# Last stage of a graph layer: the node tiles after the first three in two lots of 3 and 4, each carried through to the first FFN layer

**Profile.** The page is one execution under the profiler, slowest core; times in us unless marked ns, Lnnn a source line. Parts: engine busy times, 40 slices in busy tenths (PEclk is TensorE's granted clock), DMA queues, the critical chain, the costliest instruction groups (busy, mean ns, idle before and its releaser), DMA issues. The chain is left out here.

```text
span 1039.7 us, 17826 instructions
## 1 busy us (share of the span) xinstructions
PE 987.0 (95%) x6733; PEld 752.3 (72%) x6733; DVE 863.3 (83%) x1224; ACT 483.9 (47%) x785; POOL 245.4 (24%) x341
## 2 busy tenths in 40 slices
PE   5999999989999999988998998999978999999897
PEld 4567666656666666688998998544448999999773
DVE  4989889615699996789899991799999999999835
ACT  1112222325466567855675773311115766666360
POOL 3020202014236873632111110011002222111023
PEclk9999999989999999999999998999988999999979
DMA  8302201025253110569999983576519999996003
GB/s 274 100 21 82 61 21 41 26 82 204 97 170 104 46 45 8 140 143 234 264 217 215 253 184 82 165 168 147 149 38 243 213 198 194 209 254 143 1 1 99
DMA packets 44496, 138.70 MB, mean 133 GB/s; under 512 B 7153, under 2 KB 12705, under 8 KB 41626
## 3 DMA queue, kind: packets, MB, share of 16 engines
q0 software_dynamic: 15952, 63.60, 30.1%
q1 hardware_dynamic: 25684, 68.73, 21.3%
q10 hardware_dynamic: 2794, 5.50, 1.5%
HBM read 66.81 MB, written 19.81 MB: 83 GB/s over the span
## 5 line engine op out<-in xcount | busy, mean ns | idle before, releaser
L1518 PE MATMUL p_sums<-h,work 125*125 (+1 forms) x1300 | 148.3, 276 | 4.5 <-ACT work L1465 4.5
L1518 PE MATMUL p_sums<-h,counts_then_work 125*125 (+1 forms) x1300 | 147.7, 275 | 4.4 <-ACT counts_then_work L1465 4.4
L1518 PEld LDWEIGHTS p_sums<-h,work 125*125 125x125 f32 x1300 | 147.1, 190 | 4.8 <-issue 4.8
L1518 PEld LDWEIGHTS p_sums<-h,counts_then_work 125*125 125x125 f32 x1300 | 146.4, 189 | 4.6 <-issue 4.6
L984 ACT ACTIVATE relu_scores<-p_scores 125x500 f32<-125x500 f32 x200 | 102.9, 593 | 79.7 <-PE p_scores L1133 79.6
L1465 ACT ACTIVATE counts_then_work<-counts_then_work,a_src_times_slope 125x1250 f32<-125x1250 f32 x80 | 106.6, 1337 | 68.9 <-DMA counts_then_work<-weights_then_logs 38.5
L1465 ACT ACTIVATE work<-work,a_src_times_slope 125x1250 f32<-125x1250 f32 x79 | 102.9, 1336 | 54.2 <-DVE work L1355 29.3
L1350 DVE SCALAR_TENSOR_TENSOR counts_then_work<-weights_then_shift_rows,a_src_times_rest 128x1250 f32<-128x1250 f32 x80 | 118.4, 1512 | 1.6 <-PE p_sums L1518 1.4
L1350 DVE SCALAR_TENSOR_TENSOR work<-weights_then_shift_rows,a_src_times_rest 128x1250 f32<-128x1250 f32 x76 | 112.6, 1515 | 6.7 <-PEq L813 3.1
L1147 PE MATMUL p_heads<-relu_scores,v 125*64 125x250 f32 x800 | 95.3, 380 | 0.0
L1043 DVE CUSTOM_DVE_ANT_0 weights_then_logs<-weights_then_logs 125x1250 bf16<-125x1250 f32 x40 | 62.3, 1557 | 25.4 <-ACT weights_then_logs L966 22.4
(11 more groups left out here) (328 smaller groups left out, 1492.2 us busy)
## 6 DMA issues: line engine op xcount, KB each, us to landing
counts_then_work<-weights_then_logs POOLq DMA_DIRECT2D x48, 625.0 KB, 8.6
weights_then_shift_rows<-shift_rows SPq DMA_DIRECT2D x16, 1250.0 KB, 7.5
work<-weights_then_logs POOLq DMA_DIRECT2D x31, 625.0 KB, 8.3
weights_then_logs<-a_src_rows SPq DMA_DIRECT2D x8, 625.0 KB, 14.5
h_rows<-weights_then_logs SPq DMA_DIRECT2D x10, 451.5 KB
counts_then_work<-a_src_rows SPq DMA_DIRECT2D x7, 625.0 KB, 3.8
h<-h_rows SPq DMA_DIRECT2D x3, 1128.8 KB
weights_x<-in_L_mix_w_qkv ACTq DMA_DIRECT2D x3, 1024.0 KB, 16.2
```

Source lines behind the costliest of these rows:

```text
L1518: last = pe.matmul(p_o[i][d // PB][0:R, d % PB * OW:(d % PB + 1) * OW], p[j][0:R, d * R:(d + 1) * R], values, start=j == 0 and d % PB == 0 ...
```

**Starting point.**

| | us |
|---|---|
| median of 3 runs | 1035.17 (1030.39 to 1039.35) |
| profiled execution: its own time | 1041.44 |
| profiled execution: span | 1039.7 |
| TensorE busy | 987.0 (95% of the span) |
| first instruction of VectorE in the last stage | 968.64 |
| first transpose of the last stage | 968.63 |
| first statistics of the seven tiles done, their bias begins | 976.99 |
| end of the last product with w2 | 1034.37 |

**Task.**

```python
x = x + log_softmax(gnn_out) + mix_out
hs = layernorm(x)
logits = hs @ router_w.T                       # [1250, 64]
probs, idx = top_k(softmax(logits), 2)
# position of each (token, k) inside its expert; kept if pos < 512
h = gelu(hs @ w1.T + b1, approximate=False)    # [1250, 256]
y = h @ w2.T + b2                              # [1250, 512]
out = x + sum_k(where(keep, probs, 0)) * y
```

**Modification.** The groups become (0..2), (3..5), (6..9). VectorE treats the second and the third group as lots of their own: sum, statistics, inverse root and normalise for three tiles, then for four. TensorE makes transposes, router and hidden layer of a group before it turns to the next; the positions come after all three layers, and the 30 unread transposes are gone. The last layer's second half uses the logits' bank, and waits until ScalarE has read the logits.

```diff
--- before.py
+++ after.py
@@ -1979,8 +1979,10 @@
 
     T, D, KC, N, NE, F = s.T, s.D, s.KC, s.N, s.NE, s.F
     KF = F // 128
-    GROUPS = ((0, 3), (3, 7), (7, T))
+    GROUPS = ((0, 3), (3, 6), (6, T))
     NG = len(GROUPS)
+    STARTS = [t0 for t0, _ in GROUPS]
+    assert 2 * NG == 6
     LOT = GROUPS[0][1]
     EARLY = GROUPS[1][1]
     RING = f.RING
@@ -2017,8 +2019,7 @@
 
         def h_bank(g, k):
             t0, t1 = GROUPS[g]
-            w = (t1 - t0) * R
-            return p_h[(2 * g + k) % len(p_h)][:, 0:w]
+            return (p_h + [p_l])[KF * g + k][:, 0:(t1 - t0) * R]
 
         (last_out, last_inv_ready, exps_done, logs_ready, lse_ready, xT_done, xT_out, l_done, logits_out,
          h_done, h_out, top_ready, probs_ready, chosen, pos_done, y_done, y_out, fin_ready, consts, x1_ready, chain, pool_chain) = (
@@ -2076,8 +2077,8 @@
 
             def hidden(g, m):
                 t0, t1 = GROUPS[g]
-                if 2 * g + m == len(p_h):
-                    pe.wait_ge(h_out, 1)
+                if KF * g + m == len(p_h):
+                    pe.wait_ge(logits_out, NG)
                 for k in range(KC):
                     last = pe.matmul(h_bank(g, m), f.w1T[:, k, m * 128:(m + 1) * 128], xT[:, k, t0 * R:t1 * R],
                                      start=k == 0, stop=k == KC - 1)
@@ -2087,7 +2088,7 @@
             def product(t):
                 if t >= RING:
                     pe.wait_ge(y_out, t - RING + 1)
-                pe.wait_ge(h_out, 1 if t == 0 else 2 if t < RING - 1 else NG)
+                pe.wait_ge(h_out, 1 if t == 0 else 2 if t < GROUPS[1][1] else NG)
                 for m in range(KF):
                     last = pe.matmul(p_h[RESULT_BANKS[t % RING]][0:R, :], hT[:, m, t * R:(t + 1) * R], f.w2T[:, m, :], start=m == 0, stop=m == KF - 1)
                 last.then_inc(y_done, 1)
@@ -2107,29 +2108,21 @@
                                          skip_group_check=True)
                 last.then_inc(pos_done, 1)
 
-            for t in range(*GROUPS[0]):
-                turn(t)
-            router(0)
-            for m in range(KF):
-                hidden(0, m)
-            keep_clock(pe, p_h[2 + KF - 1], ident, 30)
-            for g in range(1, NG):
+            for g in range(NG):
                 for t in range(*GROUPS[g]):
                     turn(t)
                 router(g)
-            for m in range(KF):
-                hidden(1, m)
+                for m in range(KF):
+                    hidden(g, m)
             positions()
-            for m in range(KF):
-                hidden(2, m)
             for t in range(T):
                 product(t)
 
         @block.scalar
         def _(act):
             def exp(t):
-                if t in (0, LOT):
-                    act.wait_ge(neg_ready, 2 if t else 1)
+                if t in STARTS:
+                    act.wait_ge(neg_ready, STARTS.index(t) + 1)
                 if t:
                     act.wait_ge(exps_done, t)
                 act.activation(junk, x1[:, t, :], ACT.Exp, bias=ls_neg[:, t:t + 1], accum_out=ls_sums[:, t:t + 1])\
@@ -2182,22 +2175,24 @@
         def _(dve):
             link = Chain(dve, chain)
 
-            def second_lot():
-                own, part = slice(f.early, D), slice(0, f.early)
+            def last_totals():
                 link(dve.tensor_scalar(last_total[:, :], last_raw[:, :, s.C2], 1e-16, None, ALU.add))
                 link(dve.reciprocal(last_inv[:, :], last_total[:, :]))
                 dve.sem_inc(last_inv_ready, 1)
-                for t in range(LOT, T):
+
+            def later_lot(t0, t1):
+                own, part = slice(f.early, D), slice(0, f.early)
+                for t in range(t0, t1):
                     last = dve.tensor_tensor(mix[:, t, part], mix[:, t, part], x1[:, t, part], ALU.add)
                 link(last)
-                for t in range(LOT, T):
+                for t in range(t0, t1):
                     last = dve.bn_stats(f.stat[:, t, 0, :], mix[:, t, part])
                 link(last)
-                dve.wait_ge(last_out, T - LOT)
-                new = x1[:, LOT:T, own]
-                link(dve.tensor_tensor(new, new, f.gnn_bias[:, None, own].to_broadcast([R, T - LOT, D - f.early]), ALU.add))
-                f.row_statistics(dve, link, LOT, T)
-                for t in range(LOT, T):
+                dve.wait_ge(last_out, t1 - LOT)
+                new = x1[:, t0:t1, own]
+                link(dve.tensor_tensor(new, new, f.gnn_bias[:, None, own].to_broadcast([R, t1 - t0, D - f.early]), ALU.add))
+                f.row_statistics(dve, link, t0, t1)
+                for t in range(t0, t1):
                     if t >= RING:
                         dve.wait_ge(xT_done, t - RING + 1)
                     f.normalise(dve, t)
@@ -2232,7 +2227,9 @@
                 dve.scalar_tensor_tensor(fin[t % RING], yb[t % RING], gate[:, t:t + 1], mix[:, t, :], ALU.mult, ALU.add)\
                    .then_inc(fin_ready, 1)
 
-            second_lot()
+            last_totals()
+            for lot in GROUPS[1:]:
+                later_lot(*lot)
             dve.wait_ge(consts, 1)
             dve.wait_ge(logits_out, 2)
             choose(0, EARLY)
```

**Effect.** Run time stayed within half a per cent, down by 0.47%.

| | before | changed |
|---|---|---|
| median of 20 runs each, us | 1035.54 (1028.59 to 1040.09) | 1030.69 (1024.07 to 1034.96) |
| profiled execution: own time, us | 1041.44 | 1028.53 |
| profiled execution: span, us | 1039.7 | 1026.8 |
| its last stage, first transpose to end of the last product, us | 65.7 | 56.7 |
| mean granted clock of the profiled execution | 0.973 | 0.987 |

The ratio is 0.9953 (95% interval 0.9933 to 0.9974): the change is worth 0.5%, 4.9 us between the medians. The forecast was 11.4 us. The two profiled executions lie 12.9 us apart in their own times, so they are not a typical pair.

A forecast was written before the change was run, and what follows sets the result against it. It took the chain of waits to run through VectorE's first lot of seven, then TensorE to the end. Summed steps moved the output products from 1017.02 to 1005.7, everything 11.3 to 11.5 us earlier: 1024 us, between 1018 and 1031.

The forecast's parts named there:

- a second gain, clock no longer lost: Last stage: TensorE, at half clock for much of 20 us before, was summed at full clock, within the 11.3 to 11.5 us.
- the first lot of three arrives in time and the gap closes: Last stage's start: first normalise at 977.9 instead of 984.0, before TensorE is free at 979.25; fillers can go.
- the second lot of four arrives about when TensorE is free: After the first two layers: VectorE's first normalised tile of four at 990.2, TensorE free at 990.0; just in time.
- the length of the new path at full clock: TensorE up to the output products: transposes, routers, layers and positions end at 1005.7 instead of 1017.02.
- the number that this path was held against: Start of the output products in the trace of the kernel before, 1017.02, against the summed 1005.7.
- a stage without a gap keeps its clock: Last stage from 979.25: TensorE works at full clock once the gap closes, giving about 1024 us.
- a fall at the last four tiles: Half clock through those tiles' transposes, router and layer costs 1.6 + 3.3 + 6.7 us: 1036; no separate chance given.
- a short fall of the clock: Half clock at the last four tiles' transposes and router alone: 1028 us; no separate chance given.

The follow-up runs named there:

- the eleven-fold stage: Kernel before with its last stage made ten times more behind a short lead-in: 2229.12 us; without the 30 unread transposes 2259.11 us.

**Why the prediction was wrong about the size.**

**The main cause.** The change takes a wait of 5.5 us (30 unread transposes and 2.06 us of idle time) out of TensorE's path and puts one of 0.64 back. With TensorE at 2.4 GHz throughout, the last stage takes 58.8 us before and 54.2 after. These 4.6 us are nearly all of the measured 4.9 us between the medians. The forecast of 11.4 us added a second gain, clock no longer lost, and the averages show none. Over all plain runs the two programs lie 4.0 us apart (2.4 to 5.6), with a mean granted clock of 0.9816 in 51 runs of the kernel before and 0.9813 in 31 of the changed one. With the last stage and its real lead-in, the heads of the second graph layer, repeated to seven passes in one program, the stage lost 2.3 us to the lower clock before and 2.5 after, each uncertain by 1 us or more.

**Right: the first lot of three arrives in time and the gap closes.** The forecast put the first normalise 9.3 us after the stage's start, in time for the end of the first layer; it came at 9.5, and the transposes followed the layer without a wait.

**Right: the second lot of four arrives about when TensorE is free.** The sum had 21.6 us after the stage's start for the first normalised tile; the trace has 21.1 for the start of that normalise and so 21.6 for its end. At full clock TensorE waits 0.64 us for it.

**Right: the length of the new path at full clock.** The forecast let the output products begin 37.1 us after the stage's start. At full clock they began at 36.7 to 36.8, as in one plain trace of the changed kernel. In the first trace after the change they began at 39.2, since the second layer ran partly at 1.2 GHz and took 7.84 us instead of 5.26.

**Wrong: the number that this path was held against.** The forecast subtracted a full-clock sum (37.1 us to the first output product) from the same point in one trace of before (48.4 us). In that trace the stage had a mean clock of 0.87 of full over 65.7 us, which is 17 us at half clock (0.13 x 65.7 x 2). At full clock the same point lies at 41.5 us, so the comparison of like with like is 41.5 against 36.7, 4.8 us; the other 6.9 us were the clock of one execution (48.4 less 41.5). That stage took 65.7 us, while the mean of seven passes with the same lead-in is 61.1. The page warned of it: the profiled execution took 1041.44 us where the median was 1035.17, and its mean clock, 0.973, is lower than that of 51 of the 53 runs of the kernel before whose clock was recorded later.

**Wrong: that a stage without a gap keeps its clock.** The forecast's likeliest case had the clock full from the end of the first layer on, and named only a fall at the last four tiles, at 1028 to 1036 us. But five of the seven passes with the real lead-in lost clock, 0.8 to 7.4 us each (55.0 to 61.6 against 54.2). The range of 1018 to 1031 held the measured 1030.69 by 0.3 us, and by luck: it was wide enough for a short fall of the clock in the changed kernel (1028), while what moved the result was the costly trace of before.

**Why the kernel before lost no more than the changed one.** Its wait was also a cushion. In one plain trace of the kernel before, the clock fell in the first router and the first layer, which took 3.97 and 7.51 us instead of 2.83 and 5.26. The 2 us of idle time behind them vanished, and the next transposes began only 1.1 us late. Over the seven passes the lower clock made TensorE's work 24.9 us longer before the change and the passes only 16.0; after it, 20.4 and 17.3. So in these passes the change saved a little clock, 0.6 us of work a pass, and gave it back because less of a fall is absorbed: a removed wait takes away both its cost and what it absorbed.

**What depends on the lead-in.** When the last stage was repeated behind a short lead-in of about 200 products, the two traces lost 5.2 and 1.0 us a pass to the clock, and by the medians the change was worth 7.7 us a pass, 3.0 more than at full clock. So the second gain is not impossible; the plain programs do not show it. The Trainium skill, "TensorE: Matmul & The Clock Gate", section "Part 1: The HAM clock gate (the "warmup" mystery)", says that the window in which TensorE's activity is watched runs free of the kernel, so that one kernel has more or fewer slow matmuls from run to run. The trace agrees as far as it goes: identical instructions took 58.8 to 65.7 us in the seven passes before the change.

**What stays open.** Why the short lead-in costs the kernel before more clock than the real one was not isolated. And the stage behind the whole unrepeated program was traced only four times on each side: 65.7, 63.2, 68.7 and 65.7 us before, 56.7, 54.2, 56.6 and 55.0 after, 10 us apart. The six repeats behind the real lead-in, which ran on other data, took 58.8 to 61.5 us before, so those four are all longer. The times of the whole programs do not bear a gap of 10 us out, as they are 4.0 apart. Nor did the changed kernel lose the rest ahead of the stage: the code there is the same, and in these traces its stage began at 967.2 us in the mean and that of the kernel before at 969.0. What the record does show is that the traced executions are not typical. The two of the plain kernel before took 1041.44 and 1036.77 us where the mean is 1034.5, the two of the changed kernel 1028.53 and 1026.85 where it is 1030.5. That the four long stages are chance is therefore likely, not shown. The 4.6 to 4.7 us at full clock do not depend on it.

**What to carry to other kernels.**

Before a sum at full clock is subtracted from a trace, take the clock out of the trace as well: read the granted clock of the stretch, and compare the profiled execution's time and clock with the median's. A gain that rests on clock no longer lost needs many executions to be believed: compare the mean time and the mean clock of all of them. Repeating the stage behind its real lead-in gives several samples in one trace, though the repeats need not match the first pass. When a wait is taken out, ask which falls of the clock it used to absorb.

**What the runs showed of the hardware.**

- The same stage on the same chip lost between 0 and 6.9 us to the granted clock from pass to pass before the change (58.8 to 65.7 us), and between 0 and 7.4 after (54.2 to 61.6), with no difference in what the stage issued.
- A fall can come without a long wait of TensorE. In the first trace of the changed kernel TensorE paused for 0.34 and 0.68 us between 976.0 and 977.6 and was busy without a break from 979 on; the clock was full until 979, 0.61 from 979 to 981 and 0.50 from 981 to 985. At the start of the same stage pauses of 0.86, 0.34 and 0.68 us had left the clock full (1.00 from 964.5 to 977.6).
- The time lost is not the time at half clock halved when a wait follows. In the seven passes before the change the work grew by 24.9 us and the passes by 16.0.
- Unread transposes held the clock only in part: without them the eleven-fold stage took 30 us more, but ten of eleven passes with them lost clock as well.
